# Two quarters of x loaded in natural order, and the first sixteen tiles in blocks of four chunks

## What was changed

Quarter 2 becomes natural too (NAT_Q 3 to 2, so 16 turned tiles and 16 natural ones). Its eight chunks are mixed in tiles 5 to 12, those of quarter 3 in tiles 14 to 21. The 16 turned tiles come in the order quarter 0 chunks 0 to 3, quarter 1 chunks 0 to 3, quarter 0 chunks 4 to 7, quarter 1 chunks 4 to 7. The loads of weights, biases and natural x, and the gathers of x for the residual, are placed anew. `tile_of(r)` replaces `r // CHUNKS, r % CHUNKS`. The diff, cut to its core:

```diff
@@ -13,10 +13,11 @@
 HW = TW // 2
-NAT_Q = 3
+NAT_Q = 2
 TURNED = NAT_Q * CHUNKS
 NATURAL = TILES - TURNED
-NAT_STEP = 12
+BLOCK = 4
+NAT_STEP = 5
 T_RING, N_RING = 6, 4
@@ -91,6 +92,7 @@
+        LOADS = [(0, 1), (1, 2), (2, 4), (4, 6), (6, CHUNKS)]
         s_perm, s_first, s_cond, s_experts = sem("s_perm"), sem("s_first"), sem("s_cond"), sem("s_experts")
@@ -101,14 +103,15 @@
         s_gathered_second = [sem(f"s_gathered_second{c}") for c in range(CHUNKS)]
+        s_gathered_third = [sem(f"s_gathered_third{c}") for c in range(CHUNKS)]
         s_gathered_last = [sem(f"s_gathered_last{c}") for c in range(CHUNKS)]
...
         s_t_in = [sem(f"s_t_in{k}") for k in range(T_RING)]
-        s_up = [sem(f"s_up{n}") for n in range(4)]
-        s_dn = [sem(f"s_dn{n}") for n in range(4)]
+        s_up = [sem(f"s_up{n}") for n in range(len(LOADS))]
+        s_dn = [sem(f"s_dn{n}") for n in range(len(LOADS))]
         s_trans, s_xp = sem("s_trans"), sem("s_xp")
@@ -119,16 +122,26 @@
-        LOADS = [(0, 1), (1, 2), (2, 4), (4, CHUNKS)]
         REST = (QT - 1) * PAIRS * 16
+        def tile_of(r):
+            if r >= TURNED:
+                return r // CHUNKS, r % CHUNKS
+            block, k = r // (NAT_Q * BLOCK), r % (NAT_Q * BLOCK)
+            return k // BLOCK, block * BLOCK + k % BLOCK
         def natural_of(r):
-            return r - NAT_STEP if NAT_STEP <= r < NAT_STEP + NATURAL else None
+            if NAT_STEP <= r < NAT_STEP + CHUNKS:
+                return r - NAT_STEP
+            if TURNED - 2 <= r < TURNED - 2 + CHUNKS:
+                return r - (TURNED - 2) + CHUNKS
+            return None
...
-            if n + NAT_STEP < TURNED - 1:
+            if n <= CHUNKS:
                 return ps[:, HB:HB + 2, 0:HALF]
@@ -199,23 +212,28 @@
             tile_upped(1)
+            load_x(2, 0)
+            sp.wait_ge(s_bias_out, 16)
+            load_bias(1)
+            tile_upped(2)
+            load_x(2, 1)
+            load_bias(2)
+            tile_upped(3)
+            load_x(2, 2)
+            tile_upped(4)
             load_up(3)
             load_dn(3)
-            sp.wait_ge(s_bias_out, 16)
-            tile_upped(2)
-            load_bias(1)
             tile_upped(5)
-            load_x(3, 0)
-            tile_upped(CHUNKS - 1)
-            load_bias(2)
-            load_x(3, 1)
-            tile_upped(CHUNKS + 1)
-            load_x(3, 2)
-            load_bias(3)
+            load_x(2, 3)
             for n in range(NATURAL):
                 put_natural(n)
-                if n == 0:
-                    load_x(3, 3)
+                if n == 1:
+                    load_up(4)
+                    load_dn(4)
+                if n in (4, 6, 8, 10):
+                    load_x(3, n // 2 - 2)
+                if n == 5:
+                    load_bias(3)
             sp.wait_ge(s_scattered, TILES * 16)
@@ -234,9 +252,15 @@
+            def gather_third(c):
+                pool.indirect_dma_start(out=g[:, c, 2, :], out_offset=None, in_=xt_third,
+                                        in_offset=bass.IndirectOffsetOnAxis(ap=perm_sb[:, c:c + 1], axis=0),
+                                        ).then_inc(s_gathered_third[c], 16)
             def gather_last(c):
-                pool.indirect_dma_start(out=g[:, c, 2:QT, :].rearrange("p q n -> p (q n)"), out_offset=None, in_=xt_last,
+                pool.indirect_dma_start(out=g[:, c, 3, :], out_offset=None, in_=xt_last,
                                         in_offset=bass.IndirectOffsetOnAxis(ap=perm_sb[:, c:c + 1], axis=0),
@@ -244,7 +268,7 @@
                     return
-                q, c = r // CHUNKS, r % CHUNKS
+                q, c = tile_of(r)
                 pool.wait_ge(s_upped, (r - T_RING + 1) * MC)
@@ -265,18 +289,23 @@
             pool.wait_ge(s_perm, 16)
-            for c in range(CHUNKS):
-                if c >= 4:
-                    pool.wait_ge(s_upped, c - 3)
+            for c in range(BLOCK):
                 gather(c)
+            for c in range(BLOCK):
+                pool.wait_ge(s_upped, c + 1)
+                gather_second(c)
             pool.wait_ge(s_idx, QT)
...
                 scatter(r)
-                if r < CHUNKS:
+                if r < BLOCK:
+                    gather(BLOCK + r)
+                elif r < CHUNKS:
                     gather_second(r)
                 elif r < 2 * CHUNKS:
-                    gather_last(r - CHUNKS)
+                    gather_third(r - CHUNKS)
+                if r > 12 and r % 2 and (r - 13) // 2 < CHUNKS:
+                    gather_last((r - 13) // 2)
@@ -393,16 +422,22 @@
                     return
+                q, c = tile_of(r)
                 if i == 0:
+                    if q == 2:
+                        dve.wait_ge(s_gathered_third[c], 16)
+                    elif q == 3:
+                        dve.wait_ge(s_gathered_last[c], 16)
                     dve.wait_ge(s_down, r + 1)
...
                     dve.wait_ge(s_final, 2 * r + 1)
-                rows = g[:, r % CHUNKS, r // CHUNKS, :]
+                rows = g[:, c, q, :]
                 nc.vector.tensor_tensor(rows, ps[:, YB + i, :], rows, ALU.add).then_inc(s_final, 1)
...
                 rows = g[:, r % CHUNKS, r // CHUNKS, lo:hi]
+                dve.wait_ge(s_gathered_last[r % CHUNKS], 16)
                 dve.wait_ge(s_down_col, n)
@@ -515,13 +550,11 @@
                     return
-                q, c = r // CHUNKS, r % CHUNKS
+                q, c = tile_of(r)
                 if q == 0:
...
                     pe.wait_ge(s_gathered_second[c], 16)
-                elif q == 2:
-                    pe.wait_ge(s_gathered_last[c], 16)
                 bank = trans_bank(r)
@@ -544,11 +577,11 @@
                     return
-                q = r // CHUNKS
+                q, c = tile_of(r)
                 pe.wait_ge(s_xp, r + 1)
...
                     pe.wait_ge(s_mixw, 1)
-                elif r == CHUNKS:
+                elif r == BLOCK:
                     pe.wait_ge(s_mixw, 3)
@@ -566,10 +599,10 @@
                     return
-                c = r % CHUNKS
+                q, c = tile_of(r)
                 if n == 0:
                     for k, (lo, hi) in enumerate(LOADS):
-                        if r == lo:
+                        if (q, c) == (0, lo):
                             pe.wait_ge(s_up[k], 16)
@@ -659,7 +692,7 @@
     xn = np.ascontiguousarray(a["x"]).reshape(TOK, D)
-    xt_first, xt_second, xt_last = (np.ascontiguousarray(xt[:, lo:hi]) for lo, hi in ((0, TW), (TW, 2 * TW), (2 * TW, TOK)))
+    xt_first, xt_second, xt_third, xt_last = (np.ascontiguousarray(xt[:, lo:hi]) for lo, hi in ((q * TW, (q + 1) * TW) for q in range(QT)))
     perm = np.ascontiguousarray(a["L0_ffn_perm"].reshape(CHUNKS, P).T)
```

More of the change, by code:

```diff
@@ L43, with adaln_ffn @@
 C_ALL = C_WK + OB * CH
-def adaln_ffn(nc, xt_first, xt_second, xt_last, xn, perm, packed, up_l, down_l, out):
+def adaln_ffn(nc, xt_first, xt_second, xt_third, xt_last, xn, perm, packed, up_l, down_l, out):
     f32, i32 = mybir.dt.float32, mybir.dt.int32
@@ L680 @@
     arrays, args = {}, []
-    for name, v in (("xt_first", xt_first), ("xt_second", xt_second), ("xt_last", xt_last), ("xn", xn), ("perm", perm), ("packed", packed), ("up_l", up_l), ("down_l", down_l)):
+    for name, v in (("xt_first", xt_first), ("xt_second", xt_second), ("xt_third", xt_third), ("xt_last", xt_last), ("xn", xn), ("perm", perm), ("packed", packed), ("up_l", up_l), ("down_l", down_l)):
         arrays[name] = v
```

## The computation

```python
h = gelu(embedding @ W0 + b0);  h = gelu(h @ W1 + b1)
att = softmax(h @ W2 + b2)
agg_w = einsum('bk,koi->boi', att, weight[..., 0]);  agg_b = att @ bias_k
y = einsum('boi,bih->boh', agg_w, x) + agg_b[:, :, None]
t = y.reshape(4 * 512, 1024)[:, perm].reshape(2048, 16, 64)
t = gelu(einsum('bhd,hdm->bhm', t, up))
t = einsum('bhm,hmd->bhd', t, down).reshape(2048, 1024)[:, argsort(perm)]
out = x + t.reshape(x.shape)
```

## Where the time went without the edit

| what | value |
|---|---|
| median of 3 runs (lowest to highest) | 154.87 us (153.83 to 156.6) |
| the profiled execution's own time | 153.66 us |
| its span in the profile | 151.8 us |
| PE busy | 145.4 us, 96% of the span |
| DVE, ACT, POOL busy | 79.4, 70.4, 62.6 us |
| chain that ended last | PE 95%; ACT, DVE, POOL 1% each |
| granted TensorE clock | 1.00 in every stretch |
| PE idle in 105 to 151.8 us, put down to a wait | none listed |
| DMA moved | 26.75 MB, 176 GB/s on average |
| VectorE, 128 x 512 out of PSUM: xp copy, t add, t_nat add, final add | 691, 681, 691, 688 ns |
| GpSimd, one indirect DMA issue | 970 to 985 ns |
| load of a quarter's bias (mix_b), issue to landing, median | 5.0 us |

### One profiled run, no edit

How to read it: one execution, slowest core, us unless ns; L and a number is a source line. 1 busy time by engine, 2 the same in 40 slices (tenths; PEclk the granted TensorE clock), 3 DMA queues, 4 the chain that set the end, 5 groups by cost and what they waited for, 6 DMA issues and landing times.

```text
span 151.8 us, 6169 instructions
## 1 busy us (share of the span) xinstructions
PE 145.4 (96%) x2799; PEld 68.9 (45%) x2799; DVE 79.4 (52%) x130; ACT 70.4 (46%) x79; POOL 62.6 (41%) x69
## 2 busy tenths in 40 slices
PE   6799999999999999999999999999999999999990
PEld 3374455455445444555456455564543333332240
DVE  2153365655566566556685576755643334444330
ACT  3775743335555433455423553245545555555530
POOL 2712715455543434553335523122345555552242
PEclk9999999999999999999999999999999999999999
DMA  4672989425637686558998777623044455444113
GB/s 112 167 186 77 280 273 321 158 94 168 230 104 229 233 259 201 184 201 252 253 250 242 257 209 182 245 73 133 13 143 140 138 172 176 140 138 140 71 69 138
DMA packets 12153, 26.75 MB, mean 176 GB/s; under 512 B 1632, under 2 KB 6112, under 8 KB 12128
## 3 DMA queue, kind: packets, MB, share of 16 engines
q0 software_dynamic: 5632, 18.88, 40.2%
q1 hardware_dynamic: 6352, 7.48, 15.5%
q10 hardware_dynamic: 144, 0.00, 0.1%
HBM read 15.86 MB, written 10.49 MB: 174 GB/s over the span
## 4 chain that ended last, share of the span: by engine, by line
PE 95%; ACT 1%; DVE 1%; POOL 1%; issue 0%
PE ps L588 36%; PE ps L611 34%; PE ps L559 8%; PE ps L537 6%; PE ps L509 2%; PE ps L620 2%; PE ps L431 2%; PE ps L470 1%; ACT L290 1%; PE ps L532 1%; POOL out L263 1%; PE ps L455 0%; PE ps L483 0%; ACT expd L290 0%; DVE busy L321 0%
## 5 line engine op out<-in xcount | busy, mean ns | idle before, releaser
L316 ACT ACTIVATE hid<-ps 128x1024 f32<-128x1024 f32 x64 | 62.1, 1021 | 70.4 <-PE ps L588 70.4
L588 PE MATMUL ps<-t,up_w 64*64 64x512 f32 x512 | 61.0, 590 | 0.0
L263 POOL DMA_INDIRECT out<-g,idx x32 | 31.1, 971 | 68.7 <-DVE g L401 66.4
L611 PE MATMUL ps<-hid,dn 64*64 64x512 f32 x480 | 58.9, 594 | 0.0
L401 DVE TENSOR_TENSOR g<-ps,g 128x512 f32<-128x512 f32 x60 | 41.3, 688 | 30.3 <-PE ps L611 29.9
L588 PEld LDWEIGHTS ps<-t,up_w 64*64 64x64 f32 x512 | 17.3, 134 | 22.3 <-issue 21.5
L359 DVE COPY xp<-ps 128x512 f32<-128x512 f32 x22 | 15.2, 691 | 21.4 <-PE ps L537 20.8
L611 PEld LDWEIGHTS ps<-hid,dn 64*64 64x64 f32 x480 | 14.8, 134 | 18.5 <-issue 9.6
L559 PEld LDWEIGHTS ps<-mix_w,xp 64*64 64x64 f32 x768 | 15.5, 134 | 12.9 <-issue 9.2
L537 PEld LDWEIGHTS ps<-cond,g 64*64 64x64 f32 x672 | 13.8, 134 | 11.6 <-issue 11.6
L373 DVE TENSOR_TENSOR t<-ps,mix_b 128x512 f32<-128x512 f32 x24 | 16.4, 681 | 3.9 <-PE ps L559 3.9
(11 more groups left out here) (49 smaller groups left out, 28.0 us busy)
## 6 DMA issues: line engine op xcount, KB each, us to landing
x_nat<-xn SPq DMA_DIRECT2D x4, 512.0 KB, 4.9
t_dram<-t_nat SPq DMA_DIRECT2D x8, 256.0 KB, 3.6
mix_b<-bias_dram SPq DMA_DIRECT2D x3, 256.0 KB, 5.0
up_w<-up_l SPq DMA_DIRECT2D x1, 512.0 KB, 5.7
dn<-down_l SPq DMA_DIRECT2D x1, 512.0 KB, 7.6
out<-g,idx POOLq DMA_INDIRECT x32
up_w<-up_l SPq DMA_DIRECT2D x2, 128.0 KB, 2.4
dn<-down_l SPq DMA_DIRECT2D x2, 128.0 KB, 3.6
```

The costliest lines, as they stand in the source:

```text
L263: pool.indirect_dma_start(out=out, out_offset=bass.IndirectOffsetOnAxis(ap=idx[:, c, q:q + 1], axis=0), in_=g[:, c, q, :], in_offset=None) ...
L316: nc.scalar.activation(hid[:, r % 2, c, :, :], ps[:, HB + 2 * c:HB + 2 * c + 2, :], ACT.Gelu).then_inc(s_gelu, 1)
L588: last = nc.tensor.matmul(ps[half(j), HB + 2 * n + e, :], up_w[half(e), c, n * P + j * DH:n * P + (j + 1) * DH], t[half(e), r % T_RING, :] ...
L611: last = nc.tensor.matmul(ps[half(e), YB + i, :], dn[half(i), c, e, n, :], hid[half(i), r % 2, n, e, :], start=(n == 0), stop=(n == MC - 1))
```

## Forecast, written ahead of the run

TensorE was taken to bound every stage; 3.3 us saved on eight tiles against 0.7 us of waits gave -2.6 us, from 154.9 to 152.3 us. It predicted 152.2 us, range 150.9 to 154.2.

## Measured

The kernel now needs 2.8% more time.

The changed kernel took 158.33 us (median of 4 runs, 157.86 to 158.67) beside 154.35 us for the kernel before (4 runs): a ratio of 1.028, 95% interval 1.022 to 1.033. It is slower, where 152.2 us was forecast. The profiled execution took 158.67 us, its span is 156.6 us against 151.8 us.

The account below looks back on a forecast made before the run.

Parts of the forecast that it names:

- the sum of tile periods and the semaphore waits is all that counts: Whole kernel: TensorE bounds every stage, busy 96% of the span, so only tile periods and waits opened by the new order count.
- two waits added: Tile 24 waiting for its gather, 0.6 us, and tile 4 for the bias of quarter 1, 0.1 us.
- eight tiles go from 4.37 to 3.95 us, 3.3 us less: Eight tiles change from turned to natural, 4.37 to 3.49 us plus 0.46 us per chunk: 3.3 us less on TensorE.
- a tile of quarter 3 takes 3.49 us: Natural-quarter tiles, without their chunk's 0.46 us, keep the 3.49 us read from the kernel before.
- tile 24, the first of quarter 3, waits 0.6 us for its gather behind the store of the last chunk: Last chunk mixed in tile 21: data need 8.2 us, TensorE arrives after 8.3 us; 0.6 us put for stretching.
- nothing else waits: Beyond tile 24 and the bias at tile 4, the forecast's sum priced no other wait.
- The bias of quarter 1: Wanted at tile 4 instead of tile 8, behind a 512 KB load of x; just in time, 0.1 us added.
- The strongest way to the other side: Added transfers make TensorE wait at tile 4 and most quarter 2 and 3 tiles: 8 us, about 159.5 us; slower 0.08.

## Review

### Why the prediction was wrong

The main cause: TensorE ran out of instructions. Its program comes in blocks of 256 instructions, by 16 KB DMA packets (20 packets for the 5215 instructions recorded), and in tiles 5 to 12 four of them came too late. These eight tiles took 43.7 us instead of 38.6 us: 5.0 us lost, more than the whole gain. In all the change gained 3.3 us and lost 5.0 us there, 1.9 us at two late gathers and 0.8 us in slower tiles, 4.4 of the 4.8 us by which the span grew.

- **That the sum of tile periods and the semaphore waits is all that counts** was the step that failed. The forecast took every tile at the period seen in the kernel before, with two waits added. The stalls that decided the result have no semaphore. Two things meet. The change moves the natural chunks from tiles 12 to 19 up to tiles 5 to 12, so that a block of instructions is used up in about 4.8 us there instead of 5.5 us; and it puts six of the eight loads of natural x, the last weight loads and all eight stores of quarter 2 on the DMA queues in and just ahead of that stretch. Four packets there start 3.3 to 3.8 us after their block was entered, each followed by a stall, where the latest of the kernel before was 2.3 us and eight of ten took 1.3 us or less.

  With 1.0 us for the packet and 1.4 us until TensorE goes on, my estimate from these rows is that a delay beyond some 2.4 us stalls it (4.8 - 1.0 - 1.4).

  With the instructions of `trans`, `mix` and `natural` halved and every transfer kept, the stalls were gone, eight tiles took 8 x 4.74 us, and the kernel fell from 158.33 to 152.48 us; the kernel before fell by 1.5 us only, to 152.18 us. With four extra loads alone, in the old order, two packets were 3.1 to 4.0 us late, but the kernel lost only 0.7 us in the median and 1.6 us in the profiled execution.
- The Trainium skill ("Runtime: NRT & Kernel Launch", "Instruction fetch mechanics") says that instructions come in 16 KB blocks of 256, fetched by the sequencer's own DMA queue while the page before is run, and that the cost of a crossing is "mostly hidden". The 16 KB packets and the spacing of the stalls agree; in the kernel before it is hidden, in the changed one it is not, and there the measurement decides.
- **That eight tiles go from 4.37 to 3.95 us, 3.3 us less,** held as to the work: 256 matmuls fewer, and where neither instructions nor data were late a natural chunk still cost 0.46 us and a tile of the turned kind 4.37 us. It shows in no total, since other terms took it; even with the instructions halved and no such stall, the changed kernel's 152.48 us (151.5 to 153.2) is not below the 152.18 us of the kernel before in the same form.
- **That a tile of quarter 3 takes 3.49 us** missed by 0.07 us, on a dozen tiles, 0.8 us. The diff adds a wait for the gathered x to VectorE's final add. Two waits became two instructions, the first of them holding the wait for `down`, and the add came 65 ns after it on a loop without slack. With the wait for x on a one-element memset ahead, the period was 3.49 us again; that kernel's total, 156.1 to 158.5 us, is too spread to show it. The added wait stands in the diff, and the forecast gave it no price.
- **That tile 24, the first of quarter 3, waits 0.6 us for its gather behind the store of the last chunk** was right in kind; it was 1.1 us. That store landed after 3.9 us instead of 3.6 us, and the gather was issued 0.7 us later.
- **That nothing else waits:** the gather for tile 18, issued at 90.8 us in a stretch in which the DMA engines were busy at 0.9 and more, landed 7.2 us later instead of 3.4 us and cost 0.8 us. Without quarter 3's loads of x it was in time. The bias of quarter 1, feared for 0.1 us, cost nothing.
- The strongest way to the other side was put as slow transfers that make TensorE wait for data at many tiles, 159.5 us. The total came near it by another road, which is luck: data were late at two tiles, instructions in four blocks.

What stays open is which transfers hold an instruction packet up. Leaving out seven of eight loads of natural x took 1.8 us off the eight tiles, and a packet was still 4.5 us late behind one store and two weight loads of 256 KB. Leaving out only quarter 3's took 1.9 us off. Neither removes the stalls. Halving the instructions does; it made a block last 6.9 to 7.9 us, and only one packet in those tiles was over 1.9 us late (3.1 us, without a stall), so how much the longer block and the earlier packets did each is open too.

### What to carry to other kernels

Where TensorE issues many small matmuls, count its instructions per microsecond and look when the 16 KB packets of the instruction queue start: in this kernel 256 instructions had to last longer than the packet's delay, its own microsecond and 1.4 us more. Fewer, wider matmuls bought more here (5.9 us) than thinner traffic (1.8 and 2.7 us), though in the form tried they give wrong values, as two pairs are filled from one. A stall in the middle of a group that has no semaphore, at a distance of multiples of 256 instructions from the next, is the sign. Rather than adding a second wait to an instruction in a tight loop, hang it on an instruction ahead that runs in idle time.

### What the runs showed of the hardware that was not expected

TensorE resumed 1.3 to 1.5 us after the end of a late packet in eleven such stalls of 0.5 us and more, in five kernels. Where instructions are there, twice as many matmuls of half the width cost little more: a group of 32 with 64 columns took 0.46 us, one of 16 with 128 columns 0.43 us.

In two profiles (the changed kernel with half the instructions, and with one load of natural x) the first `up` starts at 14.0 us instead of 12.7 us, with the same instructions up to there: from 7.4 to 11.4 us matmuls run slower, the eight transposes of tile 0 in 0.69 instead of 0.46 us. The granted clock reads 1.00 in both, so the rows don't name the cause. The runs of the first of these spread from 151.5 to 153.2 us, about as much.
